# Attention of a transformer stack on one core: value products issued for two blocks at a time, behind eight transposed scores

**Profiler page.** How to read it: one execution, slowest core, us unless ns; L and a number is a source line. 1 busy time by engine, 2 the same in 40 slices (tenths; PEclk the granted TensorE clock), 3 DMA queues, 4 the chain that set the end, 5 groups by cost and what they waited for, 6 DMA issues and landing times. The chain is left out here.

```text
span 5387.6 us, 72176 instructions
## 1 busy us (share of the span) xinstructions
PE 4725.5 (88%) x28132; PEld 3108.0 (58%) x28132; DVE 3304.6 (61%) x3937; ACT 2124.8 (39%) x3450; POOL 1122.3 (21%) x848
## 2 busy tenths in 40 slices
PE   5879999999999755599997778774999999979999
PEld 3512222222222144488886334434899999968888
DVE  5578888888888344322222687775677676644443
ACT  1037777776677501122222434332222222223332
POOL 1432112222211020244442000000233333310000
PEclk9979999999999875799998889886999999989999
DMA  6543454443444184443433101109645444455543
GB/s 215 184 68 56 62 86 78 66 78 67 76 70 70 46 309 147 130 81 81 86 79 91 59 24 47 47 26 316 136 100 99 99 99 98 97 157 181 175 177 129
DMA packets 470402, 578.35 MB, mean 107 GB/s; under 512 B 32032, under 2 KB 384672, under 8 KB 461728
## 3 DMA queue, kind: packets, MB, share of 16 engines
q1 hardware_dynamic: 262816, 399.15, 28.6%
q10 hardware_dynamic: 182784, 142.62, 11.2%
q0 software_dynamic: 24576, 33.57, 3.8%
HBM read 297.23 MB, written 227.67 MB: 97 GB/s over the span
## 5 line engine op out<-in xcount | busy, mean ns | idle before, releaser
L743 DVE TENSOR_REDUCE att_nmx<-att_s 128x1 f32<-128x1024 f32 x1024 | 1204.9, 1219 | 230.9 <-PE att_s L653 227.6
L729 ACT ACTIVATE att_pt<-att_sT 128x512 f32<-128x512 f32 x2048 | 1058.9, 603 | 470.2 <-PE att_sT L670 469.6
L653 PE MATMUL att_s<-att_KT,att_QT 96*128 96x512 bf16 x2048 | 790.1, 390 | 48.1 <-DMA att_KT<-att_hi 38.0
L670 PE MATMUL att_sT<-att_QT,att_KT 128*128 128x512 bf16 x2048 | 778.2, 383 | 6.1 <-ACT att_pt L729 6.1
L1895 POOL TENSOR_TENSOR sl_lg<-sl_lg,sl_sm 128x512 f32<-128x512 f32 x256 | 319.5, 1269 | 1498.6 <-DVE sl_sm L2033 1498.6
L670 PEld LDWEIGHTS att_sT<-att_QT,att_KT 128*128 128x128 bf16 x2048 | 197.6, 97 | 650.1 <-ACT att_pt L729 466.9
L684 PE MATMUL att_o<-att_pt,att_va 128*32 128x512 f32 x4096 | 553.4, 607 | 0.0
L1906 PE MATMUL sl_lp<-sl_phi,sl_xT 128*128 (+1 forms) x4160 | 491.0, 277 | 36.5 <-DMA sl_xT<-xnT 22.8
L1906 PEld LDWEIGHTS sl_lp<-sl_phi,sl_xT 128*128 128x128 f32 x4160 | 478.4, 193 | 43.5 <-issue 43.5
L2146 PE MATMUL cb_op<-cb_y,cb_exT 128*128 128x256 f32 x2048 | 485.5, 380 | 0.0
L1944 PE MATMUL sl_acc<-sl_lg,sl_xn 128*128 128x128 f32 x4096 | 478.3, 275 | 0.0
(11 more groups left out here) (217 smaller groups left out, 6075.3 us busy)
## 6 DMA issues: line engine op xcount, KB each, us to landing
lg<-sl_raw ACTq DMA_DIRECT2D x128, 512.0 KB, 6.0
cb_ex<-lg SPq DMA_DIRECT2D x64, 1024.0 KB, 5.9
xnT<-n_xnT ACTq DMA_DIRECT2D x48, 512.0 KB, 5.5
n_x<-x SPq DMA_DIRECT2D x18, 1024.0 KB, 10.2
sl_w<-in_L_ffn_W SPq DMA_DIRECT2D x68, 256.0 KB, 3.5
qk<-qkv_turned ACTq DMA_DIRECT2D x64, 256.0 KB, 3.2
att_qin<-qk SPq DMA_DIRECT2D x64, 256.0 KB, 9.1
xn<-n_xn ACTq DMA_DIRECT2D x16, 1024.0 KB, 9.6
```

What stands on the lines that cost most here:

```text
L653: ins = pe.matmul(s[i % 2][:, c, :], QT[n % NB][0:ROWS, h, t * P:(t + 1) * P], KT[n % NB][0:ROWS, h, c * 512:(c + 1) * 512], start=True, s ...
L670: pe.matmul(sT[:, idx % 3, :], KT[g % NB][:, h, kt * P:(kt + 1) * P], QT[g % NB][:, h, step // 4 * 512:(step // 4 + 1) * 512], start=True, ...
L729: act.activation(pt[:, step % 2, h, c, :], sT[:, idx % 3, :], ACT.Exp, scale=HD ** -0.5).then_inc(exp_done, 1)
L743: dve.tensor_reduce(nmx[n % 2][:, t, h:h + 1], s[i % 2][:].rearrange("p c k -> p (c k)"), AX.X, ALU.max, negate=True).then_inc(freed, 1)
```

**Timings so far.**

- time, median of 3 runs: 5393.15 us (5390.27 to 5396.76)
- span of the profiled execution: 5387.6 us
- TensorE matmul (PE) busy: 4725.5 us, 88%
- VectorE (DVE) busy: 3304.6 us, 61%
- ScalarE (ACT) busy: 2124.8 us, 39%
- attention, first to last reduction of plain scores: 294.9 to 1802.5 us
- attention, last value products start: 1855.7 us

**Computes.**

```python
x = x + _L0_attn_ref(_layernorm(x), ...)      # the change acts here
x = x + _L0_ffn_ref(_layernorm(x), ...)
x = x + _L1_attn_ref(_layernorm(x), ...)
x = x + _L1_ffn_ref(_layernorm(x), ...)

# _L0_attn_ref
scores = jnp.einsum('bhqd,bhkd->bhqk', q, k) / jnp.sqrt(HEAD_DIM)
attn = jax.nn.softmax(scores, axis=-1)
ctx = jnp.einsum('bhqk,bhkd->bhqd', attn, v)
return ctx @ Wo + bo
```

**Change tried.** Only the order of TensorE's instructions in the attention loop changes; the matmuls, their operands and their waits stay. A step now issues eight transposed scores (T) and four plain items, by halves (a, b), in the order T a T b T a T b T T a b T T a b, and then the value products of both blocks of the step before, one block right behind the other.

```diff
                 before = None
                 for g in range(NG):
                     todo = items_of(g)
-                    for k in range(SINGLES):
-                        score_T(g, k)
-                        if todo:
-                            score(todo[0], (k % 2,))
-                            if k % 2 == 1:
-                                todo.pop(0)
-                                if todo and todo[0][0] == "t":
-                                    score(todo.pop(0))
-                        if k % HG == HG - 1:
-                            if before is not None and before[2] == k // HG % 2:
-                                times_v(*before)
-                                before = (before[0], before[1], 1) if before[2] == 0 else None
-                            if k % (2 * HG) == 2 * HG - 1:
-                                before = (g, k // (2 * HG), 0)
+                    for step in range(STEPS):
+                        k = 2 * HG * step
+                        for part in "TaTbTaTbTTabTTab":
+                            if part == "T":
+                                score_T(g, k)
+                                k += 1
+                            elif todo:
+                                score(todo[0], (0,) if part == "a" else (1,))
+                                if part == "b":
+                                    todo.pop(0)
+                                    if todo and todo[0][0] == "t":
+                                        score(todo.pop(0))
+                        if before is not None:
+                            for c in range(2):
+                                times_v(*before, c)
+                        before = (g, step)
                 for c in range(2):
                     times_v(NG - 1, STEPS - 1, c)
```

**Effect.** Change in run time: +1.7%.

| | before | after |
|---|---|---|
| time, median | 5391.71 us (5387.21 to 5396.76) | 5483.20 us (5478.39 to 5487.29) |
| ratio, 95% interval | | 1.0172 (1.0157 to 1.0186) |
| span of the profiled execution | 5387.6 us | 5485.4 us |
| last reduction of plain scores starts | 1802.5 us | 1899.0 us |

The change is slower by 91 us. The loss lies in attention: in the profiled executions its last reduction starts 96.5 us later, and the span grows by 97.8 us.

The account below looks back on a forecast made before the run. TensorE was taken to bound the loop before, and late score buffers to delay it after. Steps (+57 us) plus evacuation and last group (about +10 us) gave 5460 us, slower by 1.2%, range 5405 to 5500 us.

Parts of the forecast that it names:

- Pairing saves 0.25 us of TensorE's work a step: TensorE's value products: one entry and one drain fewer, work falls to about 5.45 us a step if nothing waits.
- The fourth plain item waits for its buffer: Plain scores in a step's run: fourth item starts near 3.55 us, so the step ends at about 5.93 us.
- ScalarE's waits: Exponentials hold the sixth and eighth transposed score by 0.1 to 0.25 us, within the gap VectorE's wait already makes.
- The loss of a step: Attention steps of two blocks: each grows by 0.23 us, over 248 steps +57 us.
- The evacuation of the output: After both value blocks: delays exponentials about 0.1 us in 64 cases; with a small last-group loss, about +10 us.
- these two terms: The whole predicted loss in attention: +57 us from the steps, about +10 us from evacuation and the last group.
- The other side: Attention steps: early buffer releases keep waits under 0.1 us, saving 0.15 us a step, 5355 us; chance of faster 0.11.

**Why the prediction was right in direction and in the mechanism of the step, and short by a quarter.**

The main cause of the 91 us: with the value products of two blocks put together, four plain items (scores that VectorE only reduces to a maximum) stand in one run of scores, and TensorE waits for VectorE to free one of two score buffers. A step of two blocks takes 5.887 us instead of 5.692; with VectorE's reductions halved it takes 5.71 in an ordinary step, with ScalarE's exponentials halved 5.887 still, and with both halved 5.438. These 0.195 us make 48 us over 248 steps. The stage grew by 98 us in the profiled executions; the other 50 us lie outside the regular steps, 43 of them in two places that the prediction did not cost.

- *Pairing saves 0.25 us of TensorE's work a step, which leaves 5.45.* Right: 5.692 - 5.438 = 0.25, measured with both engines behind the buffers relieved. One block takes 1.06 us, two together 1.92. (The terms as printed, 16 x 0.22 + 1.10 + 0.86, add up to 5.48; the 0.22 is rounded up.)
- *The fourth plain item waits for its buffer until about 3.55 us into the step, and the step ends at 5.93.* Right but for 0.04 us: the item's weights load 3.49 us into the step, and the step is 5.89. What made this safe to forecast was that two reductions back to back (2.35 us) and the start of the first (1.08 us) stood in the trace already. The saving was given back, and 0.195 us on top.
- *ScalarE's waits lie within the same gap.* Right: halving the exponentials alone moved the step by less than 0.01 us.
- *The loss of a step is 0.23 us, +57 us in all.* Close: 0.195 us, 48 us.
- *The evacuation of the output (ScalarE's copy of the finished products out of PSUM), now behind both blocks, costs 0.1 us each time, and the last group loses a little: +10 us.* Wrong for the evacuation: in the changed kernel a step with one is as long as one without (5.88 us). ScalarE is not what the step waits for last. It cost 0.13 us only in the kernel whose reductions were halved, where ScalarE did bind. The last group lost 2.5 us.
- *The sum ends with these two terms.* This is the step that failed. The prediction never costed the turn of a group, where the maxima are cast and transposed. TensorE reaches the transposes after a run that leaves VectorE further behind, and stands 1.53 us instead of 0.86 (0.39 with VectorE's reductions halved); this makes 0.66 us in each of 31 groups, 20 us. And GpSimd's 4.5-us division fell on VectorE's 0.2-us casts and subtractions in six of its eight cases instead of two: 23 us net. With the division cut to 8 of 1024 columns, the kernel fell from 5483.2 to 5448.7 us. Why the division now meets them was not tried: counted from the reciprocal of the sums, the casts come 4.8 us later than before (110.05 us instead of 105.3, on average) and the division, which waits for a transfer, only 3.5 us later (109.7 instead of 106.2).
- *The other side, 5355 us if the waits stay under 0.1 us a step.* Nothing in the changed kernel gave this; the waits sum to 5.887 - 5.438 = 0.45 us a step. With VectorE's reductions halved the kernel came to 5363.0 us, but not by this way: its steps took 5.74 us, more than the 5.692 before, and its gain lies outside them. Only with both engines' work halved did the step become shorter than before, 5.438 us, and the kernel took 5287.5 us.

That the time still lay inside the range owes something to luck: the two terms of the sum, 67 us, measured 51, and what the sum left out measured 47.

Of the change's two parts, the new order of scores with single value products is 0.2% slower than the kernel before (5398.8 us), and pairing with strict alternation is worse than the whole change (5520.2 us, 6.107 us a step). Pairing is the part that costs; the order of scores repairs half of its damage to the step (0.22 of 0.415 us).

The Trainium skill's page "SBUF — State Buffer", section "SBUF: two separate sides", says of the port pair that VectorE and GpSimd share: "The shared pair is an exclusive lock, not a bandwidth split"; whichever side starts first holds it for its whole instruction. The trace agrees: a cast that starts 0.51 us into the division ends 0.06 us after it, at 4.05 us instead of 0.20, and all six such operations of the changed kernel, 3.83 to 4.50 us long, end within 0.1 us of the division's end. Two reductions, whose source is in PSUM, took their usual 2.35 us partly beside a division in the kernel before. By that rule the price of such a collision is the rest of the division, whatever the cast's own length.

**What to carry to other kernels.**

Grouping one engine's work to save its entry and drain lengthens the run of the work between, and the engines at the other end of its buffers must keep that run's pace, not the average's: VectorE needed 4.7 us of a 5.7-us step, yet two buffers could not bridge the 1.9 us of value products that now came in one piece. Before grouping, write down for each buffer when its reader frees it, counted from the start of the run; here that gave the step within 0.04 us. Then look at the places where the regular step is broken (the turn of a group, work done once in four groups), since a change of the step's length can move such places against each other.

**What the runs showed of the hardware beyond this.**

After TensorE had stood 1.53 us ahead of the transposes (of the maxima, at the turn of a group), its granted clock fell in some groups to the lower of its two levels, half of full speed or 1.2 GHz, and not in others. The windows over one group where it fell, after the change (window, length, busy us and instructions of PE, PEld, DVE, ACT and POOL, granted clock, share of DMA, GB/s):

```profile
529.00:531.00 2.00, 0.56 (x2) 0.07 (x2) 1.89 (x6) 0.98 (x2) 0.00 (x0) 1.00 0.00 0
531.00:533.00 2.00, 1.91 (x16) 1.38 (x20) 1.86 (x3) 0.00 (x0) 0.00 (x0) 0.52 0.00 0
```

and over one where it did not:

```profile
1084.00:1088.00 4.00, 2.54 (x10) 0.61 (x8) 3.79 (x8) 2.96 (x7) 0.00 (x0) 1.00 0.00 0
1088.00:1090.00 2.00, 1.93 (x24) 1.04 (x24) 1.85 (x3) 0.00 (x0) 0.00 (x0) 1.00 0.00 0
```

Five such half groups took 27.2 us instead of 25.6, about 8 us in all. What decides it was not tried.

The clock also fell to that level at each of the six collisions of the division with a short VectorE operation, where TensorE stood 5.2 to 5.8 us, here in the group with the 4.05-us cast:

```profile
1140.00:1142.00 2.00, 0.98 (x12) 0.98 (x16) 2.00 (x2) 0.00 (x0) 0.00 (x0) 0.50 0.00 0
1142.00:1144.00 2.00, 2.00 (x15) 0.77 (x9) 1.22 (x3) 0.00 (x0) 1.02 (x1) 0.50 0.00 0
```

Such a half group took 5.9 us more than the typical one, of which the longer wait accounts for 4.0; the work behind it ran at the lower clock.
